# Four buffers in place of three for gathered rows, a mask as a two-input comparison, and fewer waits, in a graph attention layer

## The chip, the core and the metric

The kernel runs on one core of a Trainium2 chip. Its engines work side by side, each through its own list of instructions in order, and wait for one another by semaphores: TensorE (PE in the profile, PEld for its weight loads), VectorE (DVE), ScalarE (ACT), GpSimd (POOL) and SyncE (SP), which issues DMAs here. The metric is the time of one execution in microseconds (us) on the device.

## The reference

A layer of graph attention over 50000 nodes of 256 numbers and 12500 edges sorted by destination, with 8 heads of 32:

```
h = relu(layernorm(x))
q, k, v = h @ Wq + bq, h @ Wk + bk, h @ Wv + bv
e = edge_attr @ We
alpha = sum(q[dst] * (k[src] + e), per head) / sqrt(32)
alpha = softmax of alpha over the edges with the same dst
out = segment_sum((v[src] + e) * alpha, dst) + h @ Ws + bs
return x + out
```

## The kernel before

The edges are cut into 98 tiles of 128, the nodes into 98 groups of 512 (the last one smaller). One step n does both: the node group n through layernorm and the skip product `h @ Ws`, and the edge tile n through q, k, v and the scores. Each product is made of high and low parts (`hT`, `hT_low` and the like: the low part is what the rounding of the high part left, made on VectorE from PSUM). Rows of `x` for source and destination and rows of `edge_attr` are fetched by three indirect DMAs of GpSimd (`gather`, three steps ahead) into `x_edge` and `e_in`, which have three buffers each, used in turn.

Every seven tiles form a group of 56 lines (7 tiles x 8 heads) for the softmax. Its maxima (`maxima`) are taken one step after the group's last tile and its sums (`sums_of`) a step later. Ten steps behind, a tile's values are weighted (`weigh`), multiplied on TensorE by a mask of equal destinations (`segments` makes `same`, `segment_sums` multiplies) and added to `final` (`add_sums`); a step later GpSimd scatters the rows (`scatter`).

What sets the order is the order of the code of each engine (`step` in each block), and the waits. On GpSimd a step is: `x_and_bias(n)` (x_bs = x + bias, 128 x 1024), `gather(n + 3)`, `rstd_of(n + 2)` (the power -1/2 of `var_eps`), `scatter(n - 11)`. The first gather waits for `s_part`: that VectorE's `skip_and_x` (L918), which is the last to read the buffer that is written, has run for the step that used it. `rstd_of` waits for `var_eps` of step n + 2, which VectorE makes in step n (`node_statistics`, L885).

On VectorE a step is: `segments`, `low_of_eT`, `weigh`, `edge_statistics`, `skip_and_x`, `low_of_node_hT` 0, `node_statistics` (two `bn`, then `var_eps`), `query_key`, `values`, `low_of_node_hT` 1, in some steps `maxima` or `sums_of`, `y_add` 0, `scores`, `low_of_hT` (`hT_edge_low`), `shifts` (needs `rstd`), `y_add` 1, `add_sums`. So `shift` of step n waits for GpSimd's `rstd`, and GpSimd's next `x_bs` comes behind that `rstd` and one scatter.

The tile `same` is made from `dst_row` (128 destinations in every partition) and one column of `dst_col`, both in SBUF. `rstd` and `var_eps`, which `shift` reads or comes from, and `expd`, `run_sum` and `share` of the softmax also lie in SBUF; the low parts, `x_bs`, `final`, `qk` and `v_ring` are made with one operand from PSUM.

Of the kernel before, what the change touches and what calls it, by code (L numbers as in the profile page):

```python
# [30 lines left out]
def build(nc, x, src, dst, edge_attr, Wq, bq, Wk, bk, Wv, bv, We, Ws, bs, out):  # L31
# [30 lines left out]
    AHEAD = 3  # L62
    NEG = -3.0e38
# [10 lines left out]
    with ctx:  # L74
# [3 lines left out]
        def sem(name):  # L78
            return ctx.enter_context(nc.semaphore(name))
# [4 lines left out]
        def ring(name):  # L84
            return [sem(f"{name}{r}") for r in range(AHEAD)]

# [47 lines left out]
        end_keys = sb("end_keys", [H, TILES, 2])  # L134
# [58 lines left out]
        def bank(name):  # L193
# [36 lines left out]
            .rearrange("p a d -> p (a d)").rearrange("p (g e) -> p g e", e=P)  # L230
        end_rows = [x_in[0][0:TILES, e, :] for e in range(2)]
# [49 lines left out]
        s_gath = ring("gathered")  # L281
# [196 lines left out]
        def _(pool):  # L478
# [116 lines left out]
        def _(act):  # L595
# [10 lines left out]

            def turned_scores(b):
                act.wait_ge(s_alphaT, b + 1)
                wait(act, s_below, b)
# [9 lines left out]
            def shares(b):  # L619
                act.wait_ge(s_share_T, b + 1)  # L620
                wait(act, s_weighted, (b - 1) * GT)
                act.activation(att[b % 2][:, :], ps_att, ACT.Copy).then_inc(s_att, 1)
                act.wait_ge(s_seg_sum, b + 1)
                act.activation(ends_of[:, b, 2:4], seg_sum[:, 0:P:P - 1], ACT.Copy).then_inc(s_end_sum, 1)

            def normalise_edges(n):
                r = n % AHEAD
                act.wait_ge(s_shift, n + 1)
                wait(act, s_edgeT, n)
                for k in range(2):  # L630
                    done = act.activation(edge_normed[:, k, :], x_edge[r][:, k, :], ACT.Relu,  # L631
# [3 lines left out]
            def normalise_node(n, j):  # L635
                r = n % AHEAD
                p, rows = nodes(n == FULL)
                act.wait_ge(s_shift, n + 1)
                wait(act, s_nodeT[j // 2], n)
# [80 lines left out]
        def _(dve):  # L720
# [136 lines left out]
            def low_of_node_hT(n, pair):  # L857
# [3 lines left out]
                wait(dve, s_mm[pair], n)  # L861
# [8 lines left out]
            def edge_statistics(n):  # L870
                r = n % AHEAD
                dve.wait_ge(s_gath[r], 48 * (n // AHEAD + 1))
# [3 lines left out]
            def node_statistics(n):  # L876
# [7 lines left out]
                wait(dve, s_rstd, n)  # L884
# [3 lines left out]
            def shifts(n):  # L888
                r = n % AHEAD
                dve.wait_ge(s_rstd, n + 1)  # L890
                wait(dve, s_normed[1], n + 1 - AHEAD)
# [4 lines left out]
            def y_add(n, pair):  # L896
# [4 lines left out]
                dve.wait_ge(s_xbs, n + 1)  # L901
# [13 lines left out]
            def skip_and_x(n):  # L915
                r = n % AHEAD
                dve.wait_ge(s_qs, n + 1)
                dve.tensor_tensor(final[:, n, :], ps_qs[:, D:2 * D], x_edge[r][:, 1, :], ALU.add)\  # L918
                    .then_inc(s_part, 1)

            def values(n):

                dve.wait_ge(s_k, n + 1)
                wait(dve, s_weighted, n + 1 - VR)
# [6 lines left out]
            def scores(n):  # L931
                dve.wait_ge(s_qk, n + 1)
                wait(dve, s_alphaT, n // GT - 1)
# [20 lines left out]
            def add_sums(m):  # L954
                dve.wait_ge(s_sums, m + 1)
                dve.wait_ge(s_part, m + 1)
                dve.tensor_tensor(final[:, m, :], final[:, m, :], ps_sums, ALU.add).then_inc(s_final, 1)  # L957

            def maxima(b):
# [3 lines left out]
                wait(dve, s_end_max, b)  # L963
                wait(dve, s_share_T, b)
# [351 lines left out]
```

## Time and profile before

| | |
|---|---|
| three runs | 1197.53, 1198.39, 1198.4 us (median 1198.39) |
| profiled execution | 1198.83 us, of which 1197.0 us are the span |
| granted TensorE clock, mean | 0.934 of full |
| busy in the span: DVE | 1045.6 us (87%) |
| PE | 948.4 us (79%) |
| POOL | 775.0 us (65%) |
| ACT | 552.3 us (46%) |
| DMA | 161.39 MB, 135 GB/s |

The span runs from the first to the last instruction; 1.83 us lie around it. An engine is counted as busy from an instruction's start to its end, also while the instruction itself is held up inside. In a timeline row the numbers are the start and the duration in us, then engine, line, operation, `output<-inputs` and shapes; in brackets how long the engine stood idle before it, and what ended that. `x2` at the end means that two instructions are merged in the row.

### The profile page before, as it was taken

To read this page: it belongs to the slowest core of one execution; us is meant where nothing else is said; L and a number is where in the kernel's file an instruction comes from. 1 tells how busy PE (TensorE), PEld (TensorE's weight loads), DVE (VectorE), ACT (ScalarE), POOL (GpSimd) and SP (SyncE) were. 2 spreads that over 40 slices of the span, in tenths; PEclk is the share of its full clock that TensorE was granted. 3 is DMA by queue.
4 is the path that set the end of the run, shared out by engine and by line. 5 is a ranking of instruction groups with operands and counts; after the bars stand their busy time and mean duration, and the time that the engine had idled before them with its cause. 6 is when DMAs were issued, how large, how long until landed. Compare 5 with 4: busy or idle time off the path is not lost.

```text
span 1197.0 us, 20058 instructions
## 1 busy us (share of the span) xinstructions
PE 948.4 (79%) x5916; PEld 830.7 (69%) x5916; DVE 1045.6 (87%) x1935; ACT 552.3 (46%) x1166; POOL 775.0 (65%) x606
## 2 busy tenths in 40 slices
PE   0588788888888878888888888887888878888862
PEld 0477677777777767777777777776777767777740
DVE  3698899999899999998998899998999989989952
ACT  1355555454544454545544444454455445454510
POOL 3566667667667667676676666766767666676621
PEclk9999899899999998999999999999899989999975
DMA  5244443443444444434444344444444434444322
GB/s 136 81 130 143 146 145 132 136 147 120 157 142 137 150 137 139 154 121 160 150 140 143 134 141 143 136 156 138 141 155 141 142 115 159 140 154 138 108 75 31
DMA packets 67129, 161.39 MB, mean 135 GB/s; under 512 B 13966, under 2 KB 29670, under 8 KB 67022
## 3 DMA queue, kind: packets, MB, share of 16 engines
q1 hardware_dynamic: 46502, 109.77, 27.2%
q0 software_dynamic: 18864, 48.88, 13.5%
q10 hardware_dynamic: 1656, 1.45, 0.4%
q8 instruction: 50, 0.82, 0.3%
q14 instruction: 57, 0.47, 0.1%
HBM read 98.17 MB, written 64.31 MB: 136 GB/s over the span
## 4 chain that ended last, share of the span: by engine, by line
issue 35%; DVE 30%; PE 18%; POOL 11%; DMA 1%; ACT 1%; DVEq 1%; SPq 1%; POOLq 0%; ACTq 0%
PE ps_y L1170 7%; POOL rstd L501 5%; DVE bn L873 4%; POOL e_in L511 4%; DVE hT_low L862 3%; PE ps_y L1175 3%; DVE weighted L950 3%; DVE final L957 3%; DVE final L918 3%; DVE eT_low L912 2%; PE ps_hT L1158 2%; PE ps_sums L1223 2%; DVE shift L892 2%; DVE bn L881 2%; PE ps_hT_edge L1130 2%
## 5 line engine op out<-in xcount | busy, mean ns | idle before, releaser
L511 POOL DMA_INDIRECT x_edge<-in_x,tile_rows x196 | 201.8, 1030 | 314.5 <-DVE final L918 255.1
L531 POOL TENSOR_TENSOR x_bs<-x_in,bs_all 128x1024 f32<-128x1024 f32 x98 | 234.4, 2392 | 3.6 <-DMA out_rows<-x_bs 0.9
L1170 PE MATMUL ps_y<-w_qs_high,hT_high 128*128 128x256 f32 (+1 forms) x782 | 236.5, 322 | 0.0
L640 ACT ACTIVATE normed<-x_in,shift,rstd 128x256 f32<-128x256 f32 x391 | 221.0, 590 | 0.0
L1170 PE MATMUL ps_y<-w_qs_low,hT_high 128*128 128x256 f32 (+1 forms) x782 | 217.6, 299 | 0.0
L1158 PE MATMUL ps_hT<-ident,normed 128*128 128x128 f32 (+1 forms) x782 | 124.3, 283 | 115.7 <-DVE hT_low L862 115.7
L942 DVE TENSOR_SCALAR same<-dst_row,dst_col 128x128 f32<-128x128 f32 x98 | 194.8, 1988 | 0.0
L1158 PEld LDWEIGHTS ps_hT<-ident,normed 128*128 128x128 f32 (+1 forms) x782 | 92.3, 143 | 145.5 <-issue 101.9
L663 ACT ACTIVATE hT_high<-ps_hT 128x512 fp32r<-128x512 f32 x196 | 115.5, 589 | 135.8 <-PE ps_hT L1158 135.6
L1175 PE MATMUL ps_y<-w_qs_high,hT_low 128*128 128x256 f32 (+1 forms) x782 | 166.9, 298 | 0.0
L1170 PEld LDWEIGHTS ps_y<-w_qs_low,hT_high 128*128 128x128 f32 (+1 forms) x782 | 164.3, 210 | 0.0
L1170 PEld LDWEIGHTS ps_y<-w_qs_high,hT_high 128*128 128x128 f32 (+1 forms) x782 | 164.2, 210 | 0.0
L631 ACT ACTIVATE edge_normed<-x_edge,shift,rstd 128x256 f32<-128x256 f32 x196 | 106.9, 593 | 107.2 <-DVE shift L892 106.3
L903 DVE TENSOR_TENSOR x_bs<-ps_y,x_bs 128x512 f32<-128x512 f32 x196 | 133.9, 683 | 14.7 <-PE ps_y L1175 13.6
L501 POOL TENSOR_TENSOR rstd<-var_eps,minus_half 128x6 f32<-128x6 f32 x98 | 134.9, 1376 | 8.5 <-DVE var_eps L885 6.1
L862 DVE TENSOR_TENSOR hT_low<-ps_hT,hT_high 128x512 fp32r<-128x512 f32 x196 | 132.9, 678 | 5.8 <-ACT hT_high L663 5.8
L1175 PEld LDWEIGHTS ps_y<-w_qs_high,hT_low 128*128 128x128 f32 (+1 forms) x782 | 132.1, 208 | 0.0
L521 POOL DMA_INDIRECT out_rows<-final,tile_rows x98 | 101.8, 1039 | 44.9 <-DVE final L957 19.6
L881 DVE BATCH_NORM_STATS2 bn<-x_in 128x6 f32<-128x512 f32 x196 | 127.2, 689 | 0.0
L892 DVE SCALAR_TENSOR_TENSOR shift<-bn,rstd 128x6 f32<-128x6 f32 x98 | 71.2, 727 | 56.1 <-POOL rstd L501 56.0
L511 POOL DMA_INDIRECT e_in<-in_edge_attr,tile_rows x98 | 97.9, 999 | 29.9 <-issue 29.9
L655 ACT ACTIVATE eT_high<-ps_e 128x256 fp32r<-128x256 f32 x98 | 37.9, 387 | 141.4 <-PE ps_e L1147 141.4
(150 smaller groups left out, 1966.4 us busy)
## 6 DMA issues: line engine op xcount, KB each, us to landing
x_in<-in_x SPq DMA_DIRECT2D x97, 512.0 KB, 4.4
out_rows<-x_bs SPq DMA_DIRECT2D x97, 512.0 KB, 3.0
dst_row<-dst_table SPq DMA_DIRECT2D x98, 64.0 KB, 3.5
x_edge<-in_x,tile_rows POOLq DMA_INDIRECT x196
e_in<-in_edge_attr,tile_rows POOLq DMA_INDIRECT x98
out_rows<-final,tile_rows POOLq DMA_INDIRECT x98, 3.6
final<-dst_table SPq DMA_DIRECT2D x7, 56.0 KB
x_in<-in_x SPq DMA_DIRECT2D x1, 336.0 KB, 3.9
```

The costliest lines, as they stand in the source:

```text
L501: pool.tensor_tensor(rstd[n % AHEAD][:, :], var_eps[:, :], minus_half[:, :], ALU.pow)\
L511: pool.indirect_dma_start(out=to, out_offset=None, in_=table[:, :], in_offset=bass.IndirectOffsetOnAxis(ap=tile_rows[:, n, k:k + 1], axis= ...
L531: pool.tensor_tensor(x_bs[u][0:p, 0:j, :], x_in[r][0:p, 0:j, :], bs_all[0:p, :].unsqueeze(1).to_broadcast([p, j, D]), ALU.add)\
L640: done = act.activation(normed[0:p, j, :], x_in[r][0:p, j, :], ACT.Relu, scale=rstd[r][0:p, 2 + j:3 + j], bias=shift[r][0:p, 2 + j:3 + j])
L663: act.activation(hT[pair][:, 0:count, :, 0:p], ps_hT[:, :].rearrange("a (t c p) -> a t c p", t=2, c=KC)[:, 0:count, :, 0:p], ACT.Copy).the ...
L862: dve.tensor_tensor(hT_low[pair][:, 0:count, :, 0:p], ps_hT[:, :].rearrange("a (t c p) -> a t c p", t=2, c=KC)[:, 0:count, :, 0:p], hT[pai ...
L881: dve.bn_stats(bn[n % 2][0:p, 2 + 2 * k:4 + 2 * k, :].rearrange("p r s -> p (r s)"), in_turn(x_in[r][0:p, 2 * k:2 * k + 2, :])).then_inc(s ...
L903: dve.tensor_tensor(x_bs[u][0:p, at, :], ps_y[pair][0:p, 0:count * D].rearrange("p (t d) -> p t d", d=D), x_bs[u][0:p, at, :], ALU.add).th ...
L942: dve.tensor_scalar(same[m % 2][:, :], dst_row[m % 2][:, :], dst_col[:, m + 1:m + 2], None, ALU.is_equal).then_inc(s_same, 1)
L1158: done = pe.transpose(ps_hT[:, at:at + p], normed[0:p, 2 * pair + k, chunk(c)], ident[0:p, 0:p])
L1170: pe.matmul(at, hT[pair][:, k, c, 0:p], w_qs[part][:, c, D:2 * D], start=c == 0 and part == 0, stop=False)
L1175: done = pe.matmul(at, hT_low[pair][:, k, c, 0:p], w_qs[0][:, c, D:2 * D], start=False, stop=c == KC - 1)
```

## The change

Four things are done. The order of the work is the same on every engine.

1. The gathered rows get four buffers: `ER = AHEAD + 1`, for `x_edge`, `e_in` and their semaphores. `gather(n)` then waits for the use of tile n - 4 and no longer of tile n - 3. It runs three steps ahead as before. `x_in`, `rstd` and `shift` keep three.
2. The mask `same` is made by `tensor_tensor` with the column of `dst_col` spread over 128 columns (a step of zero), in place of `tensor_scalar` with that column as the scalar.
3. Some 40 waits are left out where another wait of the same engine implies them, on all engines; some are asked only once in seven steps, or for the first tile.
4. `run_sum` shares the buffer of `run_max`, `share` that of `alphaT`, and `end_keys` lies in a part of `final`. ScalarE's copy of the scores to `alphaT` now waits for the transpose of the group's shares before.

GpSimd, one step in the middle of the program (`x_bs` is the add, `x_edge` and `e_in` are the gathers, `out_rows` is the scatter). Before:

```order
L531 TENSOR_TENSOR x_bs0<-x_in1,bs_all 128x1024 [waits y_stored0,x_arrived1]
L511 DMA x_edge1<-in_x,tile_rows 128x256 [waits edge_attr_transposed,edge_normed_ready,final_part_ready]
L511 DMA x_edge1<-in_x,tile_rows 128x256
L511 DMA e_in1<-in_edge_attr_256,tile_rows 128x256
L501 TENSOR_TENSOR rstd0<-var_eps,minus_half 128x6 [waits normed_pair_ready1,var_eps_ready]
L521 DMA out_rows<-final,tile_rows 50000x256 [waits final_ready,y_stored1,y_stored0]
```

The same step after:

```order
L530 TENSOR_TENSOR x_bs0<-x_in1,bs_all 128x1024 [waits y_stored0,x_arrived1]
L508 DMA x_edge1<-in_x,tile_rows 128x256 [waits final_part_ready]
L508 DMA x_edge1<-in_x,tile_rows 128x256
L508 DMA e_in1<-in_edge_attr_256,tile_rows 128x256
L500 TENSOR_TENSOR rstd0<-var_eps,minus_half 128x6 [waits var_eps_ready]
L520 DMA out_rows<-final,tile_rows 50000x256 [waits final_ready]
```

No instruction has moved; five waits are gone, and the one that is left at the gather asks for a count that is lower by one step.

VectorE, from the end of one step into the next (`shift` to `skip_and_x`). Before:

```order
L892 SCALAR_TENSOR_TENSOR shift<-bn,rstd 128x6 [waits normed_pair_ready1,rstd_ready]
L903 TENSOR_TENSOR x_bs<-ps_y,x_bs 128x512 [waits x_bs_ready,node_products_done1]
L957 TENSOR_TENSOR final<-final,ps_sums 128x256 [waits final_part_ready,sums_done]
L942 TENSOR_SCALAR same<-dst_row,dst_col 128x128 [waits sums_done,dst_row_arrived0]
L912 TENSOR_TENSOR eT_low<-ps_e,eT_high 128x256 [waits eT_high_ready]
L950 TENSOR_TENSOR weighted<-v_ring,att 128x256 [waits sums_done,att_ready,v_ready]
```

After:

```order
L879 SCALAR_TENSOR_TENSOR shift<-bn,rstd 128x6 [waits rstd_ready]
L891 TENSOR_TENSOR x_bs<-ps_y,x_bs 128x512 [waits node_products_done1]
L940 TENSOR_TENSOR final<-final,ps_sums 128x256 [waits sums_done]
L927 TENSOR_TENSOR same<-dst_row,dst_col 128x128 [waits dst_row_arrived0]
L900 TENSOR_TENSOR eT_low<-ps_e,eT_high 128x256 [waits eT_high_ready]
L934 TENSOR_TENSOR weighted<-v_ring,att 128x256
```

Here too the order stands; the mask has another form, and its place between the two adds and `eT_low` is the same.

The diff, cut to what is spoken of:

```diff
     AHEAD = 3
+    ER = AHEAD + 1
...
-        x_edge = [sb(f"x_edge{r}", [P, 2, D]) for r in range(AHEAD)]
-        e_in = [sb(f"e_in{r}", [P, D]) for r in range(AHEAD)]
+        x_edge = [sb(f"x_edge{r}", [P, 2, D]) for r in range(ER)]
+        e_in = [sb(f"e_in{r}", [P, D]) for r in range(ER)]
...
-        run_sum = sb("run_sum", [GH, P])
-        share = sb("share", [GH, P])
+        run_sum, share = run_max, alphaT
...
             def rstd_of(n):
                 pool.wait_ge(s_var, n + 1)
-                wait(pool, s_normed[1], n + 1 - AHEAD)
...
             def gather(n):
-                r = n % AHEAD
-                wait(pool, s_part, n + 1 - AHEAD)
-                wait(pool, s_edge_normed, n + 1 - AHEAD)
-                wait(pool, s_eT, n + 1 - AHEAD)
+                r = n % ER
+                wait(pool, s_part, n + 1 - ER)
...
             def scatter(m, stored):
-                for u in range(2):
-                    wait(pool, s_store[u], 16 * ((stored + 1 - u) // 2))
+                if stored == TILES:
+                    for u in range(2):
+                        pool.wait_ge(s_store[u], 16 * (TILES // 2))
                 pool.wait_ge(s_final, m + 1)
...
             def turned_scores(b):
                 act.wait_ge(s_alphaT, b + 1)
-                wait(act, s_below, b)
+                wait(act, s_share_T, b)
...
             def segments(m):
                 dve.wait_ge(s_row[m % 2], 16 * (m // 2 + 1))
-                wait(dve, s_sums, m - 1)
-                dve.tensor_scalar(same[m % 2][:, :], dst_row[m % 2][:, :], dst_col[:, m + 1:m + 2], None,
-                                  ALU.is_equal).then_inc(s_same, 1)
+                dve.tensor_tensor(same[m % 2][:, :], dst_row[m % 2][:, :],
+                                  dst_col[:, m + 1:m + 2].to_broadcast([P, P]), ALU.is_equal).then_inc(s_same, 1)
...
             def segment_sums(m):
                 pe.wait_ge(s_weighted, m + 1)
-                pe.wait_ge(s_same, m + 1)
-                wait(pe, s_final, m)
```

## Rows read from the trace of the kernel before

**Rows 1.** Busy us by engine in one window, with granted clock and DMA
```profile
500.00:600.00 100.00, 83.94 (x533) 74.41 (x532) 92.63 (x170) 50.17 (x106) 68.93 (x53) 0.95 0.44 145
```

**Rows 2.** Timeline of POOL, one step: start us, us, instruction, idle before
```profile
603.08 2.41 POOL L531 TENSOR_TENSOR x_bs<-x_in,bs_all 128x1024 f32<-128x1024 f32 x1
607.98 1.05 POOL L511 DMA_INDIRECT x_edge<-in_x,tile_rows  x1 [2.49 <-DVE final L918]
...
611.66 1.36 POOL L501 TENSOR_TENSOR rstd<-var_eps,minus_half 128x6 f32<-128x6 f32 x1
...
614.30 2.40 POOL L531 TENSOR_TENSOR x_bs<-x_in,bs_all 128x1024 f32<-128x1024 f32 x1
```

**Rows 3.** Timeline of DVE, the same step
```profile
602.86 2.72 DVE L942 TENSOR_SCALAR same<-dst_row,dst_col 128x128 f32<-128x128 f32 x1
...
606.78 0.40 DVE L918 TENSOR_TENSOR final<-ps_qs,x_edge 128x256 f32<-128x256 f32 x1
```

**Rows 4.** Two lines: ns least/median/most, first and last start
```profile
L942 DVE TENSOR_SCALAR same<-dst_row,dst_col x98: 271/2557/2739, 151.5 to 1172.0; 128x128 f32<-128x128 f32 x98
...
L892 DVE SCALAR_TENSOR_TENSOR shift<-bn,rstd x98: 146/167/3030, 37.3 to 1130.2; 128x6 f32<-128x6 f32 x98
```

**Rows 5.** Timeline of DVE and POOL, a product of two SBUF tensors near `x_bs`
```profile
136.12 2.91 DVE L987 TENSOR_TENSOR share<-expd,run_sum 56x128 f32<-56x128 f32 x1
...
136.55 2.33 POOL L531 TENSOR_TENSOR x_bs<-x_in,bs_all 128x1024 f32<-128x1024 f32 x1
```

**Rows 6.** Timeline of DVE, a step that begins with a held `shift`
```profile
775.64 2.74 DVE L892 SCALAR_TENSOR_TENSOR shift<-bn,rstd 128x6 f32<-128x6 f32 x1
...
782.96 0.17 DVE L885 TENSOR_SCALAR var_eps<-bn 128x6 f32<-128x6 f32 x1
...
785.23 0.68 DVE L853 TENSOR_TENSOR hT_edge_low<-ps_hT_edge,hT_edge_high 128x512 fp32r<-128x512 f32 x1
786.98 0.17 DVE L892 SCALAR_TENSOR_TENSOR shift<-bn,rstd 128x6 f32<-128x6 f32 x1 [1.07 <-POOL rstd L501]
```

**Rows 7.** Timeline of DVE and POOL, `rstd` waiting for `var_eps`
```profile
1127.32 0.17 DVE L885 TENSOR_SCALAR var_eps<-bn 128x6 f32<-128x6 f32 x1
...
1127.57 1.34 POOL L501 TENSOR_TENSOR rstd<-var_eps,minus_half 128x6 f32<-128x6 f32 x1 [3.80 <-DVE var_eps L885]
```

**Rows 8.** Timeline of DVE, the step with the groups' sums
```profile
609.04 0.17 DVE L885 TENSOR_SCALAR var_eps<-bn 128x6 f32<-128x6 f32 x1
...
612.25 0.28 DVE L987 TENSOR_TENSOR share<-expd,run_sum 56x128 f32<-56x128 f32 x1
...
613.98 2.75 DVE L892 SCALAR_TENSOR_TENSOR shift<-bn,rstd 128x6 f32<-128x6 f32 x1
```

**Rows 9.** Timeline of DVE and POOL, the step with the groups' maxima
```profile
597.83 0.17 DVE L885 TENSOR_SCALAR var_eps<-bn 128x6 f32<-128x6 f32 x1
...
599.42 1.00 POOL L511 DMA_INDIRECT e_in<-in_edge_attr,tile_rows  x1 [0.30 <-issue]
...
600.06 0.28 DVE L972 TENSOR_TENSOR expd<-alphaT,seg_max 56x128 f32<-56x128 f32 x1
```

**Rows 10.** Timeline of DVE, the longest held `shift`
```profile
982.94 3.03 DVE L892 SCALAR_TENSOR_TENSOR shift<-bn,rstd 128x6 f32<-128x6 f32 x1
```

**Rows 11.** Timeline of DVE, an early step, before any row is scattered
```profile
106.07 2.35 DVE L892 SCALAR_TENSOR_TENSOR shift<-bn,rstd 128x6 f32<-128x6 f32 x1 [0.74 <-POOL rstd L501]
...
112.51 0.17 DVE L885 TENSOR_SCALAR var_eps<-bn 128x6 f32<-128x6 f32 x1
```

**Rows 12.** Timeline of POOL, `x_bs` of steps 11 and 95
```profile
159.23 2.37 POOL L531 TENSOR_TENSOR x_bs<-x_in,bs_all 128x1024 f32<-128x1024 f32 x1
...
1121.35 2.41 POOL L531 TENSOR_TENSOR x_bs<-x_in,bs_all 128x1024 f32<-128x1024 f32 x1
```

**Rows 13.** Timeline of POOL, a long gather at the start and a late one
```profile
24.60 1.71 POOL L511 DMA_INDIRECT x_edge<-in_x,tile_rows  x1 [0.31 <-issue]
...
667.67 1.05 POOL L511 DMA_INDIRECT x_edge<-in_x,tile_rows  x1 [5.03 <-issue]
```

More of the change, by code:

```diff
@@ L82, in sem2, with ring @@
             return [sem(f"{name}{u}") for u in range(2)]
-        def ring(name):
-            return [sem(f"{name}{r}") for r in range(AHEAD)]
+        def ring(name, size=AHEAD):
+            return [sem(f"{name}{r}") for r in range(size)]
         w_e = [sb(f"w_e_{part}", [P, KC, D], F32R) for part in ("high", "low")]
@@ L230, in build @@
             .rearrange("p a d -> p (a d)").rearrange("p (g e) -> p g e", e=P)
+        end_keys = final[0:H, TILES - 3, 0:2 * TILES].rearrange("p (t e) -> p t e", e=2)
         end_rows = [x_in[0][0:TILES, e, :] for e in range(2)]
@@ L280, in build @@
         s_row = sem2("dst_row_arrived")
-        s_gath = ring("gathered")
+        s_gath = ring("gathered", ER)
         s_store = sem2("y_stored")
@@ L628, in normalise_edges @@
                 act.wait_ge(s_shift, n + 1)
-                wait(act, s_edgeT, n)
                 for k in range(2):
-                    done = act.activation(edge_normed[:, k, :], x_edge[r][:, k, :], ACT.Relu,
+                    done = act.activation(edge_normed[:, k, :], x_edge[n % ER][:, k, :], ACT.Relu,
                                           scale=rstd[r][:, k:k + 1], bias=shift[r][:, k:k + 1])
@@ L900, in y_add @@
                 dve.wait_ge(s_mm[pair], n + 1)
-                dve.wait_ge(s_xbs, n + 1)
+                if pair == 0:
+                    dve.wait_ge(s_xbs, n + 1)
                 at = slice(2 * pair, 2 * pair + count)
@@ L915, in skip_and_x @@
             def skip_and_x(n):
-                r = n % AHEAD
                 dve.wait_ge(s_qs, n + 1)
-                dve.tensor_tensor(final[:, n, :], ps_qs[:, D:2 * D], x_edge[r][:, 1, :], ALU.add)\
+                dve.tensor_tensor(final[:, n, :], ps_qs[:, D:2 * D], x_edge[n % ER][:, 1, :], ALU.add)\
                     .then_inc(s_part, 1)
             def values(n):
-                dve.wait_ge(s_k, n + 1)
-                wait(dve, s_weighted, n + 1 - VR)
                 dve.tensor_tensor(v_ring[:, n % VR, :], ps_kv[:, D:2 * D], k_sb[:, :], ALU.add).then_inc(s_v, 1)
@@ L932, in scores @@
                 dve.wait_ge(s_qk, n + 1)
-                wait(dve, s_alphaT, n // GT - 1)
+                if n % GT == 0:
+                    wait(dve, s_alphaT, n // GT - 1)
                 at = n % GT * H
@@ L977, in sums_of @@
                 dve.wait_ge(s_keep, b + 1)
-                wait(dve, s_end_sum, b)
                 dve.tensor_tensor_scan(run_sum[:, :], keep[:, 0:P], expd[:, :], 0.0, ALU.mult, ALU.add)\
@@ L1124, in edge_transposes @@
                 pe.wait_ge(s_edge_normed, n + 1)
-                wait(pe, s_hT_edge, n)
-                wait(pe, s_hT_low, n)
                 for k in range(2):
@@ L1134, in attr_transposes @@
             def attr_transposes(n):
-                r = n % AHEAD
-                pe.wait_ge(s_gath[r], 48 * (n // AHEAD + 1))
-                wait(pe, s_eTs, n)
-                wait(pe, s_eT_low, n)
-                wait(pe, s_alphaT_sb, n // GT - 1 + (n % GT >= 1))
-                wait(pe, s_att, n // GT - 1 + (n % GT >= 3))
+                r = n % ER
+                if n == 0:
+                    pe.wait_ge(s_gath[r], 48)
+                if n % GT == 1:
+                    wait(pe, s_alphaT_sb, n // GT)
+                if n % GT == 3:
+                    wait(pe, s_att, n // GT)
                 if n == 3:
@@ L1152, in node_transposes @@
                 pe.wait_ge(s_normed[pair], n + 1)
-                wait(pe, s_hT[1 - pair], n + pair)
                 wait(pe, s_hT_low_nodes[1 - pair], n + pair)
@@ L1163, in node_products @@
                 p, tiles = nodes(n == FULL)
-                pe.wait_ge(s_hT[pair], n + 1)
-                wait(pe, s_y[pair], n)
+                if pair:
+                    pe.wait_ge(s_hT[pair], n + 1)
                 for k in range(min(2, tiles - 2 * pair)):
@@ L1171, in node_products @@
                                       start=c == 0 and part == 0, stop=False)
-                    if k == 0:
+                    if k == 0 and pair:
                         pe.wait_ge(s_hT_low_nodes[pair], n + 1)
@@ L1199, in project_src @@
             def project_src(n):
-                pe.wait_ge(s_hT_low, n + 1)
-                wait(pe, s_v, n)
-                wait(pe, s_qk, n)
                 product(ps_kv[:, :], 0, w_kv)
```

28 lines of the change are left out of this document (4 added, 24 removed).

## The prediction

> **What bounds the kernel now.** I read the busy table by window first [rows 1]: between 500 and 600 us VectorE (DVE) is busy 92.6% and TensorE 83.9%, so VectorE looks like the bound. But part of that is waiting written down as work, and the loop that sets the step runs through GpSimd (POOL). The timelines of one step show it.
>
> GpSimd [rows 2]: `x_bs` (the add of x and bias) starts at 603.08, the first gather at 607.98, `rstd` at 611.66, the next `x_bs` at 614.30. The step is 11.22 us, and 2.49 of it are GpSimd waiting, ahead of its first gather, for L918 on VectorE. VectorE [rows 3]: the mask `same` starts at 602.86 and ends at 605.58, 0.09 behind the end of `x_bs` at 605.49; L918 ends at 607.18, and the gather starts 0.80 later. So the loop is: `x_bs` ends; the mask ends; four VectorE operations up to L918 (1.60); 0.80; from first gather to `rstd` 3.68; from `rstd` to `x_bs` 2.64 (a scatter lies between); `x_bs` 2.40. Sum 0.09 + 1.60 + 0.80 + 3.68 + 2.64 + 2.40 = 11.21. TensorE is not in it: 83.94 us of 100 are 9.4 us in such a step.
>
> The mask needs 271 ns at least, 2557 at the median [rows 4]: beside `x_bs` it is held until that ends. `shift` (L892), which reads two small SBUF tensors, also goes from 146 to 3030 ns [rows 4]. Each steady step has exactly one of the two held; going through the timeline of steps 11 to 95, it is the mask in 70 and `shift` in 13. A plain product of two SBUF tensors was held too: `share` took 2.91 us and ended 0.15 behind `x_bs` [rows 5], 0.28 elsewhere [rows 8].
>
> **The ring of four.** Gather n+3 now waits for L918 of step n-1, done a step ago, so the wait of 2.49 us goes. What is late next? GpSimd's own work in a row is `x_bs` 2.40, an issue gap of 0.3 to 0.8 (the 0.30 ahead of a following gather [rows 9], the 0.80 above), gathers 3.68, `rstd` to `x_bs` 2.64: 9.0 to 9.5 us a step. But `rstd` still needs `var_eps` of the same step (L885), and that closes a longer loop:
> - In a step that begins with a held `shift`, that ends at 778.38 and `x_bs` 0.03 earlier [rows 6]; `var_eps` ends at 783.13, 4.78 behind `x_bs`.
> - `rstd` starts 0.08 behind `var_eps` when it waits for it [rows 7]. The gathers end 4.0 to 4.5 behind `x_bs`, so it does wait.
> - `rstd` to next `x_bs` 2.64, `x_bs` 2.40.
>
> Sum 4.78 + 0.08 + 2.64 + 2.40 = 9.90, I use 9.91.
>
> Is `shift` held again? It is ready 0.60 behind the start of `hT_edge_low` at 785.23 [rows 6], that is 7.48 behind the end of `x_bs`, and the next `x_bs` starts at 7.50. Operations that started up to 0.60 ahead of `x_bs` were held to its end (the 3.03 us of [rows 10], less 2.40 and 0.03). So yes: the hold moves from the mask to `shift` and stays, 2.4 us a step. The gap from `rstd` to the scatter might shrink with its two waits gone; gathers without waits have a larger one, so I take nothing, at most 0.2 us a step.
>
> Twice in seven steps VectorE has the softmax of a group to do, behind `var_eps`.
> - Sums: `share` starts 3.04 behind the end of `var_eps` [rows 8], so at 4.78 + 3.04 = 7.82, inside `x_bs` (7.50 to 9.90). It is held to 9.94, and `shift` comes 1.45 behind its end [rows 8]: 11.4 instead of 9.94 with its end at 11.5. Price 1.6 us.
> - Maxima: `expd` starts 2.06 behind the end of `var_eps` [rows 9], so at 6.84, 0.66 ahead of `x_bs`. The nearest held row is 0.60 ahead [rows 10]; the free ones of the trace began over a us ahead. I take it as held, as the nearest row was: 1.6 us; the other end is 0, since `shift` would then come at 8.7 and still end with `x_bs`.
>
> Seven steps: 7 x 9.91 + 2 x 1.6 = 72.6 us. Steps 11 to 95 are 84 intervals, 962.1 us before [rows 12], 12 x 72.6 = 871 after. Three of these steps were 2.5 us longer since a gather came late without a releaser (5.03 idle instead of 2.5 [rows 13]); with about half a us of cover they still cost 2 each: 877. **Steady gain 85 us.**
>
> Before step 11 nothing is scattered. There `var_eps` ends at 112.68, 4.28 behind the `x_bs` that held `shift` (108.40) [rows 11]; 4.28 + 0.08 + 1.36 + 0.05 + 2.37 = 8.1. TensorE's 9.4 includes stretches at the lower granted clock (0.95 in [rows 1]) and modelled ends, so I take 8.5 for about eight steps that took 10.1: 13 us (8 to 18). The tail behind step 95 begins with `shift` held instead of the mask, one us later.
>
> **The mask.** As `tensor_tensor` it has both inputs in SBUF, like `share` and `shift`; free it should cost what these 128 columns cost `share`, 0.28 against 0.27. In the new loop it starts 0.9 behind the end of `x_bs`, beside the first gather, and `expd` ran free beside a gather [rows 9]. So this edit gives nothing of its own: +0.01 us a step, from 0 (free) to what a hold would make, which is a rival below.
>
> The Trainium skill (SBUF — State Buffer, "SBUF: two separate sides") says that VectorE and GpSimd share one port pair as an exclusive lock, taken by VectorE operations in a two-port mode and also by those with two SBUF inputs when the GpSimd operation reads SBUF. By that rule the new form of the mask avoids nothing, and the 2.91 us of `share` agree. If only the two-port mode counted, `share` and `expd` would run free and the sum would be 38 us lower.
>
> **Waits left out, shared buffers.** Each wait that is left out was met before the instruction's turn or is implied by another of the same chain; of those shown, only the gathers' wait had idle time with it. `run_sum`, `share` and `end_keys` lie in buffers whose last reader is a group or more away, so ScalarE's later wait (for `share`'s transpose) is met six steps ahead. All this at 0; if a cover fails, some 0.1 us at an instruction, 8 us in all.
>
> **Sum.** The profiled execution took 1198.83 us (span 1197.0), 0.4 above the median of the runs. 1198.8 - 85 - 13 + 1 = 1102.
>
> **Rivals.**
> - Maxima free: 12 x 1.6 = 19 less, **1083**. For it: 0.66 is outside the held rows. Chance 0.2.
> - `tensor_tensor` is not held: both softmax steps run free, 38 less, **1063**. Against it: `share` [rows 5]. 0.06.
> - `shift` slips in ahead of the hold; then the mask is held and GpSimd's own 9.0 to 9.5 us set the step: 84 steps at about 9.2 and softmax holds, near **1040**. Against: `shift` would have to be ready a us earlier. 0.07.
> - GpSimd becomes the bound because its gathers stretch beside mask and weighing, both with two SBUF inputs. One gather took 1.71 instead of 1.0 at the start [rows 13], beside such subtractions. 9.5 plus about 1.0 for three is 10.5 a step, partly hidden in softmax steps: **1140**. For it: gathers move to a place where they were not before. 0.10.
> - The gathers don't get free, because another wait stands at the same place (the change doesn't do what it says): 1185 to 1200, say **1195**. In the order only the L918 wait is left, one step older. 0.05.
> - Slower: a gather holds mask and weighing as `x_bs` does. The mask would wait from 0.9 to the last gather's end at 4.0, `var_eps` and the loop 2.9 later, 12.85 a step: 84 x (12.85 - 11.45) = 118 more, **1305**. It decides from a hold of 1.5 us a step. Against: `expd` beside a gather, 0.28 [rows 9]. 0.04.
>
> **How the numbers follow.** The forecast has 0.48, its own range is 1095 to 1110. 1062 to 1140 takes in the forecast, free maxima, free `tensor_tensor` and most of the stretched gathers: 0.8. Faster by over 0.2% (2.4 us, about what a measurement can tell): 0.94; within: 0.02, from the gathers that stay; slower: 0.04.
>
> **What would show it.** In the profile after: the wait of the first gather for L918 gone, `rstd` waiting for `var_eps` instead; steps of 9.9 us; `shift` at about 2.5 us in most steps and the mask near 0.28; `share` at about 2.2 and `expd` at 3 once in seven. A mask that still takes 2.5 us, or gathers well over 1.0 us, would make it wrong.

## The result and the profile after

The changed kernel takes 1114.65 us (median of 4 runs, 1112.98 to 1116.15), the kernel before 1198.39 (1197.53 to 1199.99): a ratio of 0.930, 95% interval 0.9283 to 0.9316. That is 83.7 us less. The forecast was 1102, the range 1062 to 1140. The profiled execution took 1112.98 us, with a span of 1111.2; all rows below come from it.

The busy table by window, the same 100 us as in [rows 1], in the same columns (window, then PE, PEld, DVE, ACT and POOL busy, granted clock, DMA share, GB/s):

```profile
500.00:600.00 100.00, 89.87 (x595) 80.37 (x594) 97.00 (x187) 55.12 (x117) 74.17 (x56) 0.97 0.50 158
```

VectorE is now written down as busy 97.00 us of 100, up from 92.63. That is not work alone: the timeline of one plain step, VectorE and GpSimd together (start us, us, instruction, idle before), shows where the waiting sits now. It answers to [rows 2, 3]:

```profile
600.20 2.47 DVE L879 SCALAR_TENSOR_TENSOR shift<-bn,rstd 128x6 f32<-128x6 f32 x1
600.24 2.40 POOL L530 TENSOR_TENSOR x_bs<-x_in,bs_all 128x1024 f32<-128x1024 f32 x1
602.80 1.05 POOL L508 DMA_INDIRECT x_edge<-in_x,tile_rows  x1 [0.16 <-issue]
603.52 0.28 DVE L927 TENSOR_TENSOR same<-dst_row,dst_col 128x128 f32<-128x128 f32 x1
...
604.16 1.18 POOL L508 DMA_INDIRECT x_edge<-in_x,tile_rows  x1 [0.31 <-issue]
...
605.65 1.00 POOL L508 DMA_INDIRECT e_in<-in_edge_attr,tile_rows  x1 [0.30 <-issue]
...
607.27 0.17 DVE L873 TENSOR_SCALAR var_eps<-bn 128x6 f32<-128x6 f32 x1
...
607.53 1.36 POOL L500 TENSOR_TENSOR rstd<-var_eps,minus_half 128x6 f32<-128x6 f32 x1 [0.88 <-DVE var_eps L873]
...
610.13 2.47 DVE L879 SCALAR_TENSOR_TENSOR shift<-bn,rstd 128x6 f32<-128x6 f32 x1
610.17 2.40 POOL L530 TENSOR_TENSOR x_bs<-x_in,bs_all 128x1024 f32<-128x1024 f32 x1
```

The first gather starts 0.16 us behind `x_bs` instead of 2.49 [rows 2]. GpSimd now waits 0.88 us for `var_eps`. The mask takes 0.28 beside a gather; `shift` starts 0.04 ahead of `x_bs` and is held until that ends, 2.47 us for a work of 0.15. The step is 9.93 us instead of 11.22.

The groups of VectorE by line and shape (count | busy us, mean ns | idle before):

```profile
L879 DVE SCALAR_TENSOR_TENSOR shift<-bn,rstd 128x6 f32<-128x6 f32 x98 | 144.6, 1475 | 5.1 <-POOL rstd L500 5.1
...
L953 DVE TENSOR_TENSOR expd<-alphaT,seg_max 56x128 f32<-56x128 f32 x14 | 35.3, 2521 | 0.5
L927 DVE TENSOR_TENSOR same<-dst_row,dst_col 128x128 f32<-128x128 f32 x98 | 27.3, 279 | 0.0
L967 DVE TENSOR_TENSOR alphaT<-expd,run_max 56x128 f32<-56x128 f32 x14 | 18.4, 1313 | 0.5
L959 DVE TENSOR_TENSOR_SCAN run_max<-keep,expd 56x128 f32<-56x128 f32 x14 | 17.3, 1236 | 0.4 <-ACT expd L617 0.4
```

The mask is free everywhere. In its place `shift`, `expd`, `share` (now written into `alphaT`) and `run_sum` (now in `run_max`) carry the holds.

By the starts of `x_bs`, the span divides so (the sums are the spans):

| us | before | after | difference |
|---|---|---|---|
| up to the first `x_bs` | 40.85 | 40.08 | -0.77 |
| steps 0 to 11 | 118.38 | 107.13 | -11.25 |
| steps 11 to 95, 84 intervals | 962.12 | 886.83 | -75.29 |
| behind the start in step 95 | 75.65 | 77.16 | +1.51 |

So the steady gain is 75.3 us where 85 was forecast; in the other three rows the gain is 10.5 where 12 was. The steady miss lies in the main in the two softmax steps of every seven. Rows from three groups, in time order, with TensorE (PE):

```profile
492.79 3.31 DVE L959 TENSOR_TENSOR_SCAN run_max<-keep,expd 56x128 f32<-56x128 f32 x1
...
493.40 2.41 POOL L530 TENSOR_TENSOR x_bs<-x_in,bs_all 128x1024 f32<-128x1024 f32 x1
...
560.78 0.74 PE L1167 MATMUL ps_qs<-w_qs_high,hT_edge_low 128*128 128x512 f32 x2 [2.63 <-DVE hT_edge_low L843]
...
565.49 0.42 DVE L914 TENSOR_TENSOR qk<-ps_qs,k_sb 128x256 f32<-128x256 f32 x1
...
629.46 3.13 DVE L953 TENSOR_TENSOR expd<-alphaT,seg_max 56x128 f32<-56x128 f32 x1
...
630.06 2.38 POOL L530 TENSOR_TENSOR x_bs<-x_in,bs_all 128x1024 f32<-128x1024 f32 x1
...
633.45 0.67 DVE L843 TENSOR_TENSOR hT_edge_low<-ps_hT_edge,hT_edge_high 128x512 fp32r<-128x512 f32 x1
...
634.18 1.22 PE L1167 MATMUL ps_qs<-w_qs_high,hT_edge_low 128*128 128x512 f32 x2 [2.63 <-DVE hT_edge_low L843]
...
639.31 0.17 DVE L873 TENSOR_SCALAR var_eps<-bn 128x6 f32<-128x6 f32 x1
639.74 0.43 DVE L914 TENSOR_TENSOR qk<-ps_qs,k_sb 128x256 f32<-128x256 f32 x1 [0.26 <-ACT k_sb L662]
...
642.32 2.40 POOL L530 TENSOR_TENSOR x_bs<-x_in,bs_all 128x1024 f32<-128x1024 f32 x1
...
642.88 1.98 DVE L967 TENSOR_TENSOR alphaT<-expd,run_max 56x128 f32<-56x128 f32 x1
```

`expd` starts 0.60 us ahead of `x_bs` and is held to its end. Behind it stands `hT_edge_low`, and TensorE waits 2.63 us for that. This wait is the same in all 11 groups whose `expd` is held, but the keys (`k_sb`) come late for `qk` in seven of them only. In those seven TensorE's granted clock falls in the same interval, during the wait or within 1.4 us behind it, from full to 0.5 (from 2.4 to 1.2 GHz). In the group shown it is at 0.5 from 634.01 to 637.43, and the two matmuls at 634.18 take 1.22 us where those at 560.78, at full clock, take 0.74. The window from 634 to 642 us, in the columns of the first table, has a granted clock of 0.79:

```profile
634.00:642.00 8.00, 7.82 (x45) 7.06 (x46) 7.22 (x19) 5.02 (x10) 4.19 (x4) 0.79 0.61 188
```

Where `qk` comes late, the sums of the group move nearer to the next `x_bs`. In 8 of 12 groups `share` is held there, 1.97 to 2.15 us; in the other 4 the scan `run_sum` already is, 3.31 us as at 492.79. Sorted by where the clock first falls, counted from the start of the group's `expd` (us; the intervals are from one `x_bs` to the next):

| first fall | groups | wait of `qk` | interval that begins with the held `expd` | interval with the sums |
|---|---|---|---|---|
| 4.6 behind | 3 | 0.24 to 0.29 | 12.2 to 12.3 | 11.6 |
| 6.0 to 6.1 behind | 4 | 0.84 to 0.86 | 11.6 | 13.5 |
| 16.5 to 17.6 behind | 4 | none | 11.6 | 11.6 in one, 12.0 in three |

In the twelfth group `expd` ran free, since GpSimd's scatter ahead of `x_bs` came 1.67 us late there (335.40, with 1.87 us ahead of it instead of 0.20); `shift` was held in its place, that step took 11.62 us too, and the one with the sums 12.02.

### The profile page after: what moved, and what is told of

Its sections match the earlier page's. It is cut to its first block, busy times and chain, and to the rows that moved or that the text cites. A ratio compares the mean times of both kernels' runs of the same rounds, so it can differ in the third digit from the quotient of the medians.

```text
span 1111.2 us, 16986 instructions
## 1 busy us (share of the span) xinstructions
PE 917.0 (83%) x5916; PEld 808.0 (73%) x5916; DVE 1014.4 (91%) x1935; ACT 553.4 (50%) x1166; POOL 787.1 (71%) x606
## 4 chain that ended last, share of the span: by engine, by line
DVE 59%; PE 25%; issue 9%; POOL 3%; DMA 1%; ACT 1%; SPq 1%; DVEq 0%; POOLq 0%
DVE shift L879 11%; DVE x_bs L891 7%; DVE hT_low L851 7%; DVE bn L870 6%; DVE hT_edge_low L843 4%; PE ps_kv L1162 4%; PE ps_y L1148 4%; DVE bn L862 3%; PE ps_hT L1136 3%; DVE v_ring L910 2%; PE ps_qs L1167 2%; DVE final L940 2%; DVE weighted L934 2%; DVE alpha L921 2%; PE ps_kv L1167 2%
## 5 line engine op out<-in xcount | busy, mean ns | idle before, releaser
L508 POOL DMA_INDIRECT x_edge<-in_x,tile_rows x196 | 213.5, 1089 | 64.2 <-issue 46.3
L1148 PE MATMUL ps_y<-w_qs_high,hT_high 128*128 128x256 f32 (+1 forms) x782 | 218.5, 301 | 0.0
L1148 PE MATMUL ps_y<-w_qs_low,hT_high 128*128 128x256 f32 (+1 forms) x782 | 202.4, 281 | 0.0
L1153 PE MATMUL ps_y<-w_qs_high,hT_low 128*128 128x256 f32 (+1 forms) x782 | 155.8, 280 | 0.0
L879 DVE SCALAR_TENSOR_TENSOR shift<-bn,rstd 128x6 f32<-128x6 f32 x98 | 144.6, 1475 | 5.1 <-POOL rstd L500 5.1
L1148 PEld LDWEIGHTS ps_y<-w_qs_low,hT_high 128*128 128x128 f32 (+1 forms) x782 | 147.8, 189 | 0.0
L1148 PEld LDWEIGHTS ps_y<-w_qs_high,hT_high 128*128 128x128 f32 (+1 forms) x782 | 147.6, 189 | 0.0
L1167 PE MATMUL ps_qs<-w_qs_high,hT_edge_low 128*128 128x512 f32 x196 | 67.8, 428 | 71.7 <-DVE hT_edge_low L843 71.7
L1153 PEld LDWEIGHTS ps_y<-w_qs_high,hT_low 128*128 128x128 f32 (+1 forms) x782 | 119.8, 188 | 0.0
```

Source lines behind the costliest of these rows:

```text
L508: pool.indirect_dma_start(out=to, out_offset=None, in_=table[:, :], in_offset=bass.IndirectOffsetOnAxis(ap=tile_rows[:, n, k:k + 1], axis= ...
L879: dve.scalar_tensor_tensor(out=shift[r][:, :], in0=bn[n % 2][:, :, 1], scalar=-1.0, in1=rstd[r][:, :], op0=ALU.mult, op1=ALU.mult)\
L1148: pe.matmul(at, hT[pair][:, k, c, 0:p], w_qs[part][:, c, D:2 * D], start=c == 0 and part == 0, stop=False)
L1153: done = pe.matmul(at, hT_low[pair][:, k, c, 0:p], w_qs[0][:, c, D:2 * D], start=False, stop=c == KC - 1)
```

## The experiments

Ten kernels were run, each beside the kernel before. The theory: a VectorE operation with both inputs in SBUF is held wherever it meets `x_bs`; the ring of four alone moves the gathers, and with them the mask, out of its way; `shift` and the softmax operations are caught in the mask's place. The rivals: the new form of the mask escapes the hold, the waits left out carry a part, or the hold only changes its bearer and costs nothing that an order could give back.

**The ring alone.** The buffers are shared too, to make room for the fourth, with the one wait of ScalarE that goes with it. The old mask and all other waits stand.

```diff
+    ER = AHEAD + 1
-        x_edge = [sb(f"x_edge{r}", [P, 2, D]) for r in range(AHEAD)]
+        x_edge = [sb(f"x_edge{r}", [P, 2, D]) for r in range(ER)]
...
-                wait(pool, s_part, n + 1 - AHEAD)
+                wait(pool, s_part, n + 1 - ER)
...
-                wait(act, s_below, b)
+                wait(act, s_share_T, b)
```

> The kernel before with the ring of four alone, and with the buffers shared that make room for it; mask and waits as before. Theory, the ring is everything: the gathers no longer wait for L918, shift takes the mask's place at the end of x_bs, plain steps of 9.94 us as in the changed kernel, time 1111 to 1119 us (the changed kernel: 1114.65). Rival, the other mask or the waits left out carry a part: the steps stay longer than 10.0 us and the time is above 1125.

Measured 1117.15 us, ratio 0.932 (0.9304 to 0.9336), against 0.930 (0.9283 to 0.9316) for the whole change: nearly all of the gain, and the intervals overlap. Its groups of VectorE by line:

```profile
L892 DVE SCALAR_TENSOR_TENSOR shift<-bn,rstd 128x6 f32<-128x6 f32 x98 | 148.9, 1519 | 5.2 <-POOL rstd L501 5.2
...
L942 DVE TENSOR_SCALAR same<-dst_row,dst_col 128x128 f32<-128x128 f32 x98 | 31.5, 322 | 0.0
```

The old mask, too, is out of the hold once the gathers have moved it: 322 ns on average. Plain steps take 9.93 us. The 84 intervals are 890.55 us, 3.7 more than in the changed kernel, and that lies in the softmax steps (six of 13.4 us and more instead of four), in which a scan is held.

**The mask alone.**

```diff
-                dve.tensor_scalar(same[m % 2][:, :], dst_row[m % 2][:, :], dst_col[:, m + 1:m + 2], None,
-                                  ALU.is_equal).then_inc(s_same, 1)
+                dve.tensor_tensor(same[m % 2][:, :], dst_row[m % 2][:, :],
+                                  dst_col[:, m + 1:m + 2].to_broadcast([P, P]), ALU.is_equal).then_inc(s_same, 1)
```

> The kernel before with the mask as tensor_tensor alone, ring of three and all waits kept. Theory, an operation with two SBUF inputs is held beside x_bs like the old form: the mask still takes about 2.5 us in some 70 steps, steps of 11.2 us, time 1197 to 1201. Rival, the two-input form escapes the hold: the mask takes 0.28 us, L918 ends over 2 us earlier, and the time falls by 60 us or more, to below 1140.

Measured 1203.69 us, ratio 1.0042 (1.0025 to 1.0059): slower by 0.4%, just outside what the theory expected, and far from the rival. By line:

```profile
L942 DVE TENSOR_TENSOR same<-dst_row,dst_col 128x128 f32<-128x128 f32 x98 | 199.4, 2035 | 0.0
```

The new form is held as the old one. The 4.7 us: in 71 steps each, the held mask ends 0.16 us behind `x_bs` instead of 0.09 [rows 3], and 71 x 0.07 = 5.0. So the mask edit by itself is a small loss where it is held.

**All but the ring**: the changed kernel with `ER = AHEAD`.

> The changed kernel with its ring of gathered rows set back to three: mask, waits left out and shared buffers remain. Theory, all the rest is worth nothing: the gathers wait about 2.5 us for skip and x again, the mask is held again, time 1195 to 1201. Rival, the waits left out carry a part: 1185 or less.

Measured 1203.54 us, ratio 1.004 (1.0026 to 1.0054). That is the time of the mask alone, so the waits left out and the shared buffers together give nothing that can be measured. The rival falls; the theory missed the 4.7 us of the mask here too.

**Shift moved up.** `rstd` ends 1.28 us ahead of the next `x_bs` in the plain step shown above (608.89 and 610.17), so there is room for `shift` if it doesn't stand behind scores and `hT_edge_low`.

```diff
                 y_add(n, 0)
+                if ahead < TILES:
+                    shifts(ahead)
                 scores(n)
                 if n + 1 < TILES:
                     low_of_hT(n + 1)
-                if ahead < TILES:
-                    shifts(ahead)
                 y_add(n, 1)
```

> The changed kernel with shift moved up in VectorE's order, ahead of scores and the low part of hT. Theory, shift is held only because it starts 0.04 us ahead of x_bs: rstd ends about 1.2 us ahead of the next x_bs, so shift runs in 0.15 us there; the mask then falls into x_bs and is held in its place, about 1.3 us instead of 2.4, since two operations from PSUM lie before it; GpSimd's own work in a row, 9.05 us, sets plain steps of 9.1 us; time 1030 to 1055. Rival, the hold only changes its bearer and the step keeps its length: 1105 to 1120.

Measured 1087.57 us, ratio 0.907 (0.9054 to 0.9087). The timeline of VectorE and GpSimd:

```profile
604.29 0.15 DVE L879 SCALAR_TENSOR_TENSOR shift<-bn,rstd 128x6 f32<-128x6 f32 x1
...
605.25 2.41 POOL L530 TENSOR_TENSOR x_bs<-x_in,bs_all 128x1024 f32<-128x1024 f32 x1
...
606.22 1.60 DVE L927 TENSOR_TENSOR same<-dst_row,dst_col 128x128 f32<-128x128 f32 x1
...
611.55 1.36 POOL L500 TENSOR_TENSOR rstd<-var_eps,minus_half 128x6 f32<-128x6 f32 x1
...
613.60 3.13 DVE L953 TENSOR_TENSOR expd<-alphaT,seg_max 56x128 f32<-56x128 f32 x1
...
614.20 2.38 POOL L530 TENSOR_TENSOR x_bs<-x_in,bs_all 128x1024 f32<-128x1024 f32 x1
```

In plain steps all is as the theory has it: `shift` 0.15 us, the mask held in its place for 1.60, `rstd` without a wait, and 605.25 to 614.20 is GpSimd's own row, 8.95 us. The time missed the expected 1055 by 32 us, since only plain steps were counted: `expd` is held as before, the two softmax steps still take 11.6 to 13.7 us, and the step behind them 10.87 in most groups, because late scores push `shift` into `x_bs` there.

**Softmax parts moved up.** This tests the term that the prediction missed. `shift` stays where the changed kernel has it.

```diff
                 low_of_node_hT(n, 0)
+                if b >= 0 and n % GT == 0:
+                    maxima(b)
+                if b >= 0 and n % GT == 1:
+                    sums_of(b)
                 if ahead < TILES:
                     node_statistics(ahead)
...
-                if b >= 0 and n % GT == 0:
-                    maxima(b)
-                if b >= 0 and n % GT == 1:
-                    sums_of(b)
                 y_add(n, 0)
```

> The changed kernel with the two softmax parts of a group (maxima, sums) moved up in VectorE's order, to behind the low part of the first node pair and ahead of the node statistics; shift stays where it is. Theory, the mis-sized term of the prediction: expd and run_sum are held by x_bs since they start shortly ahead of it, hT_edge_low then comes late and TensorE waits 2.6 to 3.1 us for it. Moved up they run between two x_bs, expd takes 0.28 us, only shift is held, and the two steps cost their own work, about 11.2 and 12.0 us instead of 11.6 and 12.0 to 13.5; seven steps 72.9 us instead of 73.9, time 1100 to 1106. Rival, the extra of these steps is TensorE's own work for the softmax and not a hold: seven steps stay at 73.9 us, time 1111 to 1119.

Measured 1098.45 us, ratio 0.9164 (0.9146 to 0.9183), below the interval of the changed kernel and a little below the time expected. By line, VectorE and then TensorE:

```profile
L953 DVE TENSOR_TENSOR expd<-alphaT,seg_max 56x128 f32<-56x128 f32 x14 | 4.0, 284 | 0.5
L967 DVE TENSOR_TENSOR alphaT<-expd,run_max 56x128 f32<-56x128 f32 x14 | 4.0, 283 | 0.5
...
L1167 PE MATMUL ps_qs<-w_qs_high,hT_edge_low 128*128 128x512 f32 x196 | 61.9, 397 | 7.4 <-DVE hT_edge_low L843 7.4
```

The last of these lines in the changed kernel:

```profile
L1167 PE MATMUL ps_qs<-w_qs_high,hT_edge_low 128*128 128x512 f32 x196 | 67.8, 428 | 71.7 <-DVE hT_edge_low L843 71.7
```

`expd` falls from 2521 to 284 ns, and TensorE's wait for `hT_edge_low` from 71.7 us to 7.4. The granted clock is 1.00 in the whole stretch from 140 to 1040 us, 0.96 in the changed kernel. The two steps take 11.12 and 12.02 us in 11 of 12 groups, seven steps 72.8 us. So the 1.1 us that a group cost beyond the forecast go with the holds; but the falls of the clock go with them, and this run doesn't part the two. What is left, 1.18 and 2.08 us over a plain step, is no hold: the softmax operations now stand ahead of `var_eps`, inside the loop, with their own time (the four of the sums have 0.41, 0.42, 0.94 and 0.28 us on average).

**Two orders that failed.** In the next, `shift` stands up as above, and mask and weighing stand behind the values; the run after it has the softmax parts moved up as well.

```diff
-                if behind >= 0:
-                    segments(behind)
                 low_of_eT(n)
-                if behind >= 0:
-                    weigh(behind)
...
                 query_key(n)
                 values(n)
+                if behind >= 0:
+                    segments(behind)
+                    weigh(behind)
...
```

> The changed kernel with shift moved up as in the run before, and mask and weighing moved down, to behind the values, where no x_bs runs. Theory, the mask is held only where it meets x_bs: it takes 0.28 us in every step, plain steps keep GpSimd's 8.95 us, the steps of 10.87 us behind each softmax fall to about 9, and softmax steps, still with a held expd or scan, are nearly 1 us shorter: 1035 to 1055 against the 1087.6 of shift alone. Rival, GpSimd's row sets everything and the freed mask is worth nothing: 1080 to 1090.

> The three moves together: shift up, mask and weighing down, softmax parts up. Theory, no operation of VectorE with both inputs in SBUF meets x_bs any more, so every step is GpSimd's row of 8.95 us, softmax steps too: 84 x 8.95 = 752 us in place of 887, time 975 to 1000. Rival, TensorE becomes the bound: it is busy 917 us in the changed kernel, 8.4 us a step, and its waits between stages do not pack, steps of 9.5 us and more: 1020 to 1050.

Measured 1171.78 us (ratio 0.9757, 0.972 to 0.9794) and 1160.76 (0.9675, 0.9656 to 0.9694): both far slower than expected, and no rival had it. The timeline of the second:

```profile
604.36 2.87 DVE L879 SCALAR_TENSOR_TENSOR shift<-bn,rstd 128x6 f32<-128x6 f32 x1
...
604.78 2.41 POOL L530 TENSOR_TENSOR x_bs<-x_in,bs_all 128x1024 f32<-128x1024 f32 x1
```

Mask and weighing, 0.53 us, now lie between `var_eps` and `shift`, while `rstd` follows `var_eps` directly. So `shift` starts 0.42 us ahead of `x_bs` instead of 0.96, is held to its end, and makes the next `var_eps` late: plain steps of 10.33 us that hold themselves there.

**The same order with shift one operation earlier.**

```diff
-                y_add(n, 0)
                 if ahead < TILES:
                     shifts(ahead)
+                y_add(n, 0)
                 scores(n)
```

> The order of the all-free run (mask and weighing behind the values, softmax parts early, shift up), with shift moved one operation further up, ahead of the first y add (0.60 us). There shift started 0.42 us ahead of x_bs and was held to its end. Theory, what decides is how far ahead of x_bs the operation starts, with a limit between 0.72 and 0.83 us in the traces so far: shift now starts about 1.0 us ahead, runs in 0.15 us, plain steps fall from 10.33 to about 9.0 us, time 1005 to 1030 in place of 1160.8. Rival, mask and weighing behind var_eps stretch the loop in another way and shift is held all the same: 1140 to 1165.

Measured 1032.65 us, ratio 0.8628 (0.8611 to 0.8645): 128 us less than 1160.76 by moving a 0.15 us operation past a 0.60 us one (2.65 us above the expected band). The timeline:

```profile
604.54 0.16 DVE L879 SCALAR_TENSOR_TENSOR shift<-bn,rstd 128x6 f32<-128x6 f32 x1
...
605.56 2.41 POOL L530 TENSOR_TENSOR x_bs<-x_in,bs_all 128x1024 f32<-128x1024 f32 x1
...
614.45 2.40 POOL L530 TENSOR_TENSOR x_bs<-x_in,bs_all 128x1024 f32<-128x1024 f32 x1
```

At 1.02 us ahead it is free, and the step is 8.89 us. In these steps the distance from `x_bs` decides, as the theory has it.

**The fastest order**: `shift` up, nothing new behind `var_eps`; mask, weighing and softmax parts together ahead of the node statistics.

```diff
                 low_of_node_hT(n, 0)
+                if behind >= 0:
+                    segments(behind)
+                    weigh(behind)
+                if b >= 0 and n % GT == 0:
+                    maxima(b)
+                if b >= 0 and n % GT == 1:
+                    sums_of(b)
                 if ahead < TILES:
                     node_statistics(ahead)
...
```

> The changed kernel with shift moved up, and with mask, weighing and the two softmax parts all between the low part of the first node pair and the node statistics. In the last two runs mask and weighing lay between var_eps and shift; they put the start of shift from 0.96 us ahead of x_bs to 0.42 ahead, where it is held 2.87 us. Theory: only that order failed; with nothing new behind var_eps shift runs free again 0.96 us ahead of x_bs, the mask starts just behind the end of x_bs, and every plain step is GpSimd's 8.95 us, softmax steps up to 9.5: 980 to 1005. Rival, mask or softmax still meet x_bs, since VectorE reaches them sooner in a shorter step: 1030 to 1075. Second rival, TensorE cannot follow at 8.4 us of busy time in a step: 1010 to 1040 with waits for ps_hT and ps_y.

Measured 1018.86 us, ratio 0.8503 (0.8488 to 0.8517), faster than both kernels. The timeline:

```profile
602.47 1.38 POOL L500 TENSOR_TENSOR rstd<-var_eps,minus_half 128x6 f32<-128x6 f32 x1
...
603.88 0.17 DVE L879 SCALAR_TENSOR_TENSOR shift<-bn,rstd 128x6 f32<-128x6 f32 x1
...
605.12 2.40 POOL L530 TENSOR_TENSOR x_bs<-x_in,bs_all 128x1024 f32<-128x1024 f32 x1
...
608.98 0.28 DVE L927 TENSOR_TENSOR same<-dst_row,dst_col 128x128 f32<-128x128 f32 x1
609.18 0.42 DVE L934 TENSOR_TENSOR weighted<-v_ring,att 128x256 f32<-128x256 f32 x1
...
614.11 2.41 POOL L530 TENSOR_TENSOR x_bs<-x_in,bs_all 128x1024 f32<-128x1024 f32 x1
```

The shares of the chain that ended last, first of the changed kernel, then of this one:

```profile
DVE 59%; PE 25%; issue 9%; POOL 3%; DMA 1%; ACT 1%; SPq 1%; DVEq 0%; POOLq 0%
```

```profile
POOL 44%; issue 23%; PE 19%; DVE 8%; DMA 3%; ACT 1%; POOLq 1%; SPq 1%; DVEq 0%
```

Nothing is held in a plain step, and GpSimd with its issue gaps is the bound, at 8.9 to 9.0 us a step. The time is 14 us above the expected band: the softmax steps take 9.8 us (7 of 12 groups) and 10.6 (8 of 12), not 9.5, and three of the sums steps 12.2. In or just ahead of each of these three the granted clock fell to 0.5 (at 187.91, 583.86 and 911.53). `rstd` still has 69.6 us of waiting for `var_eps` in the whole run.

**The old mask in the fastest order**, to price the mask edit where it isn't held.

> The fastest order so far (shift up; mask, weighing and softmax parts ahead of the node statistics), with the mask in its old form, tensor_scalar. Theory, away from x_bs the two forms cost the same, 0.27 against 0.28 us, and GpSimd sets the step: 1016 to 1022, as with the new form (1018.9). Rival, the old form is slower beside the gathers, which run there: mask over 0.4 us or gathers over 1.2 us, time above 1025.

Measured 1019.01 us, ratio 0.8507 (0.8492 to 0.8522): the same. By line:

```profile
L927 DVE TENSOR_SCALAR same<-dst_row,dst_col 128x128 f32<-128x128 f32 x98 | 31.9, 325 | 0.0
```

The new form takes 0.28 to 0.29 us in 97 of the 98 masks of the run before. The old one takes 0.28 in 73, and in the others 0.31 to 0.50, once 1.94; in the time that doesn't show.

## Why the forecast was right, and where it missed

1114.65 us lie inside the range of 1062 to 1140, but outside the 1095 to 1110 that the forecast gave for its own working.

- **The ring frees the gathers: right.** The wait for skip and x (L918 before, L905 now) is gone, and the ring alone gives 0.932.
- **The new loop: right.** 4.78 + 0.08 + 2.64 + 2.40 was forecast; in the plain step shown it is 4.80 from the end of `x_bs` (602.64) to the end of `var_eps` (607.44), 0.09 to `rstd`, 2.64 to the next `x_bs`, 2.40 in it. Sum 9.93 against 9.91.
- **The hold moves from the mask to `shift`: right.** It starts 0.04 ahead of `x_bs` where 0.02 was worked out.
- **Maxima, price 1.6: right in 8 of 12 groups.** `expd` is held at 0.60 ahead, and the step takes 11.63, 1.69 more than a plain one. In the 3 groups where the clock falls 4.6 us behind its start the price is 2.3. In the twelfth the same 1.68 has another cause, the late scatter.
- **Sums, price 1.6: the term that was mis-sized.** The price was 1.7, 2.1 and 3.6 us, in 4 groups each. Seven steps are 886.83 / 12 = 73.9, so the two softmax steps cost 73.9 - 7 x 9.94 = 4.3 us together, not 3.2: 12 x 1.1 = 13 us of the miss. The working took the distance from `var_eps` to `share` as 3.04 us. That holds where the clock falls late or `expd` is free (3.12 in five groups), held `expd` or not. It fails where the clock falls within 6.1 us behind `expd`: in three groups `share` comes 3.40 behind (639.48, the end of `var_eps`, to 642.88), and in four the scan `run_sum` starts 2.12 behind `var_eps` instead of 1.17 and is held itself. The working left TensorE out of the steady loop, with its clock, and so had this at nothing. By the trace the two steps together cost 4.0 to 5.3 us in these seven groups and 3.4 to 3.8 in the other five. No run changes the clock alone, so its part is read from these rows and not shown by an experiment.
- **Plain steps of 9.94 for 9.91:** 84 x 0.03 = 2.5 us of the miss.
- **Three late gathers, 6 us: misread.** The trace of the kernel before has two such gathers, at 667.67 and 966.05, each with 5.03 us ahead of it; the changed kernel has none, and no plain step longer than 9.97 us. By luck that took 6 us off the miss.
- **Early steps 13, tail +1:** 11.25 and 1.51. Plain early steps took 8.11 to 8.20, near the 8.1 of the working, but there were three of them and not eight; they gave 6.0 us. The rest came mostly from step 1, which fell from 13.63 to 10.71 and is not in the working, so the sum of 11.25 is near 13 in part by luck.
- **Mask 0, waits and buffers 0: right in this kernel,** as far as the runs can tell (ring alone against the whole change, ring of three against the mask alone). The mask alone costs 4.7 us where it is held, which the working had not seen, but the ring takes it out of the hold.

The Trainium skill (SBUF — State Buffer, "SBUF: two separate sides") has operations with two SBUF inputs share the exclusive lock with a GpSimd operation that reads SBUF. The mask alone, at 2035 ns on average, agrees.

The same section of the Trainium skill lets whichever operation starts first have the lock, so that a VectorE operation ahead of `x_bs` should run through. By the recorded starts the steady steps of this case show otherwise (0.60 us ahead and held for 3.13), and the measurement decides.

Of the rivals, "`tensor_tensor` is not held" fell with the mask alone, "the gathers don't get free" with the ring alone. "Gathers stretch" fell by the trace: only the second gather grew, from 1.00 to 1.18 us. "A gather holds mask and weighing" fell by the mask's 279 ns. "Maxima free" fell by `expd`. "`shift` slips in ahead of the hold" did not come by itself, but when the order was changed to give it, it was worth 27 us alone and 96 with mask and softmax parts placed to match.

## What to carry to other kernels

When a hold between VectorE and GpSimd is found, list every operation that can be its bearer, with its start against GpSimd's operation; freeing one hands the hold to the next, and here it gave 84 us where placing all of them gave 180. Work out the steps that are not plain with what the held step ahead of them delays, through TensorE too. Where like steps of one trace differ in length, compare the granted clock in each. And mind what is put between the two ends of a loop: 0.53 us moved behind `var_eps` cost 1.4 us a step.

## What the runs showed of the hardware that was not expected

- **The hold reaches ahead of the operation that causes it.** In the steady steps of all traces, operations with two SBUF inputs (mask, `shift`, `expd`, `share` and the scans) were held to the end of `x_bs` when they started up to 0.72 us ahead of its recorded start; from 0.83 us on they ran free. All of these `x_bs` followed a scatter on GpSimd directly. In early steps, where `rstd` and no scatter stands ahead of `x_bs`, scans that started 0.11 to 0.27 us ahead ran free, but `share` was held from 0.43 us ahead [rows 5]. So it doesn't take a scatter, and what opens the hold stays open.
- **Two SBUF inputs are not the whole condition.** `keep`, a `tensor_scalar` of one SBUF tensor, took 2.35 us beside an early `x_bs` of the changed kernel (at 115.59) and 0.20 elsewhere, while the reciprocal of the sums took its 0.94 us beside `x_bs` as anywhere (at 641.90).
- **The two forms of the mask leave the hold at different times**: 0.16 us behind `x_bs` for `tensor_tensor`, 0.09 for `tensor_scalar`, in 71 steps each.
- **Gathers don't hold VectorE**: the new mask takes 0.28 us beside the first gather in every plain step, and that gather keeps its 1.05. The old mask takes 0.35 there (57 masks of the ring alone). The second gather, which runs beside the weighing, goes from 1.00 to 1.18 us.
- **TensorE's clock fell behind waits that the holds made**: each of the 20 stretches at 0.5 ahead of the changed kernel's tail began during a wait of TensorE for `hT_edge_low` of 1.86 to 3.07 us, or up to 1.5 us behind its end. Not every such wait was followed by one (the 2.63 us ahead of 560.78 was not). With the softmax parts moved up there is none from 140 to 1040 us.
